# Four-level gated transformer block: keys padded by DMA, four heads a product, projections moved earlier, and expert rows turned by load

## The diff under test

The expert blocks are loaded turned, by a transposing DMA, and `turn_rows` and `gathered` go. The keys and values of level 3 are projected at the start of the attention of level 2, beside the gathers; their biases and the quantised weights are prepared during that attention's load and the feed-forward part of level 2. The loads of that part's weights are issued from inside the loop of the attention before it. In the attention of level 3 the keys, not the queries, are spread over a zeroed tile, by eight small DMAs a batch, and one product of 512 columns serves four heads. The two trips become one loop of 16 batches. Only the first group of four batches is normalised and quantised ahead of the loop; the other three are done inside it, stored to DRAM and loaded turned.

```diff
-            def gathered(j):
-                dve.wait_ge(m4_xt, j + 1)
-                if j >= 3:
-                    dve.wait_ge(m4_up, j - 2)
-                nc.vector.tensor_copy(m4_xg[j % 3], bank[0][:, 0:C].bitcast(BF16)).then_inc(
-                    m4_xgr, 1)
...
-            def turn_rows(j):
-                pe.wait_ge(m4_blk_in[j % 2], 16 * (j // 2 + 1))
-                if j:
-                    pe.wait_ge(m4_xgr, j)
-                for q in range(4):
-                    at = q * P // 2
-                    last = nc.tensor.transpose(bank[0][:, at:at + P // 2].bitcast(BF16),
-                                               m4_blk[j % 2][:, q * P:(q + 1) * P], identb[:, :])
-                last.then_inc(m4_xt, 1)
...
+                if j >= 3:
+                    sp.wait_ge(m4_up, j - 2)
+                sp.dma_start_transpose(m4_xg[j % 3].rearrange("p (q r) -> p q r", r=P),
+                                       dram["slots"][j * P:(j + 1) * P, :]).then_inc(m4_blk_in[j % 3], 16)
...
-            m2_pool_load(pool)
             for k in range(NPR + A2L):
+                if k == 10 * QP + A2L:
+                    m2_pool_load(pool)
...
+            a3_keys_scalar(act)
...
+            a3_keys_tensor(pe)
...
+            a3_key_load(sp)
...
+            pool.wait_ge(a2_st, 9 * H2)
...
+            a3_values_pool(pool)
...
+                        if m == 4 and g == 1:
+                            a3_weights_vector(dve)
...
+                    if g == 1 and m == 6:
+                        a3_weights_scalar(act)
...
+        a3_kT = wb[:, :]
+        a3_wk = stg[:, 0:512]
+        a3_wv = stg[:, 512:1024]
+        a3_w = stg[:, 1024:2048]
+        a3_diag = stg[:, 0:256]
+        a3_wb = stg[:, 512:1024].bitcast(BF16)
...
+        a3_kz = [c7(H3 * S) for _ in range(2)]
...
+        def a3_key_load(sp):
+            sp.wait_ge(m4_down, NB1)
+            sp.dma_start(a3_wk, dram["w3_kT"]).then_inc(load["k3"], 16)
+            sp.dma_start(a3_wv, dram["w3_vT"]).then_inc(load["k3"], 16)
+
+        def a3_keys_tensor(pe):
+            pe.wait_ge(load["k3"], 32)
+            for k in range(CK * NG):
+                o, g = k % 2, k // 2
+                if k >= 4:
+                    pe.wait_ge(a3["kr"], k - 3)
+                for c in range(CK):
+                    last = nc.tensor.matmul(bank[k % 4][:, :], a3_wk[:, c * C + o * P:c * C + (o + 1) * P],
+                                            ctxT[:, c * B * S + g * GT:c * B * S + (g + 1) * GT], start=c == 0,
+                                            stop=c == CK - 1)
+                last.then_inc(a3["kk"], 1)
+            for n in range(B // 2):
+                if n >= 4:
+                    pe.wait_ge(a3["kr"], CK * NG + n - 3)
+                for b in (2 * n, 2 * n + 1):
+                    for c in range(CK):
+                        last = nc.tensor.matmul(bank[4 + n % 4][:, (b % 2) * C:(b % 2 + 1) * C],
+                                                ctxT[:, c * B * S + b * S:c * B * S + (b + 1) * S],
+                                                a3_wv[:, c * C:(c + 1) * C], start=c == 0, stop=c == CK - 1)
+                last.then_inc(a3["kk"], 1)
+            pe.wait_ge(a3["kr"], CK * NG + B // 2)
+
+        def a3_keys_scalar(act):
+            for k in range(CK * NG):
+                o, g = k % 2, k // 2
+                act.wait_ge(a3["kk"], k + 1)
+                nc.scalar.activation(a3_kT[:, o * B * S + g * GT:o * B * S + (g + 1) * GT], bank[k % 4][:, :],
+                                     ACT.Identity, bias=col("bk")[:, o:o + 1]).then_inc(a3["kr"], 1)
+
+            va = a3_va.rearrange("p (b h v) -> p b h v", h=H3, v=A3V)
+            for n in range(B // 2):
+                act.wait_ge(a3["kk"], CK * NG + n + 1)
+                nc.scalar.activation(va[:, 2 * n:2 * n + 2, :, 0:HD3],
+                                     bank[4 + n % 4][:, :].rearrange("p (b h v) -> p b h v", b=2, v=HD3),
+                                     ACT.Copy).then_inc(a3["kr"], 1)
+
+        def a3_values_pool(pool):
+            pool.wait_ge(a3["kr"], CK * NG + B // 2)
+            va = a3_va.rearrange("p (b h v) -> p b h v", h=H3, v=A3V)
+            for b in range(B):
+                last = nc.gpsimd.tensor_tensor(va[:, b, :, 0:HD3], va[:, b, :, 0:HD3],
+                                               row("bv").rearrange("p (h v) -> p h v", v=HD3), ALU.add)
+            last.then_inc(a3["vb"], 1)
+
...
+        def a3_keys_in(sp, q):
+            sp.wait_ge(a3["kz"], q % 2 + 1)
+            if q >= 2:
+                sp.wait_ge(a3["s"], 4 * (q - 1) + 1)
+            kz = a3_kz[q % 2].rearrange("p (o r l) -> p o r l", o=2, l=S)
+            kT = a3_kT.rearrange("p (o s) -> p o s", o=2)
+            for r in range(P // HD3):
+                at = slice(r * HD3, (r + 1) * HD3)
+                sp.dma_start(kz[at, :, r, :], kT[at, :, q * S:(q + 1) * S]).then_inc(a3["kin" + str(q % 2)], 16)
+
+        def attn3_sync(sp):
+            sp.wait_ge(a2_pv, B * H2)
+            sp.dma_start(a3_w, dram["w3_qo"]).then_inc(load["wb"], 16)
+            f3_sync(sp)
+            sp.wait_ge(x_done[6], X_DONES[6])
+            sp.dma_start(a3_mask.rearrange("p (b l) -> p b l", l=S),
+                         dram["mask"].rearrange("b n l -> n b l")).then_inc(load["wb"], 16)
+            for q in range(2):
+                a3_keys_in(sp, q)
+            for q in range(2, 4):
+                a3_keys_in(sp, q)
+            for g in range(1, NG):
+                sp.wait_ge(a3["xb"], g + 2)
+                sp.dma_start(dram["xq3"][g].rearrange("b s c -> s b c"),
+                             xq3_b[g % 2].rearrange("p (b c) -> p b c", c=C)).then_inc(a3["xout"], 16)
+                sp.wait_ge(a3["xout"], 16 * g)
+                if g > 1:
+                    sp.wait_ge(a3["xin"], 64 * (g - 1))
+                for b in range(GB):
+                    at = (g * GB + b) * S
+                    sp.dma_start_transpose(xqT.rearrange("p (c s) -> p c s", c=CK)[:, :, at:at + S],
+                                           dram["xq3"][g, b]).then_inc(a3["xin"], 16)
+                for q in range(g * GB, (g + 1) * GB):
+                    a3_keys_in(sp, q)
+
...
-                def queries(q):
-
-                    dve.wait_ge(a3["qm"], i * NT3 + q + 2)
-                    dve.wait_ge(a3["s"], i * KT3 + max(4 * (q - 1), 0) + 1)
-                    for j in range(4):
-                        last = nc.vector.tensor_copy(a3_qz[q % 2][32 * j:32 * j + 32, j * 2 * C:(j + 1) * 2 * C],
-                                                     a3_qm[q % 2][32 * j:32 * j + 32, :])
-                    last.then_inc(a3["qz"], 1)
-
...
+                g = q // GB + 1
+                if g < NG and q % GB == 0:
+                    if j == 1:
+                        centred(g)
+                    if j == 2:
+                        ranged(g)
+                    if j == 3:
+                        levels(g)
...
-                def scores(k):
-                    q, j = k // 4, k % 4
-                    if j == 0:
-                        pe.wait_ge(a3["qz"], i * NT3 + q + 2)
-                        pe.wait_ge(a3["kst"], i * NT3 + q + 1)
-                    pe.wait_ge(a3["sm"], free_at(i, KT3, k, 4) + 1)
-                    for n in range(4):
-                        o = n // 2
-                        last = nc.tensor.matmul(bank[j][:, n * S:(n + 1) * S],
-                                                a3_qz[q % 2][:, (4 * j + n) * S:(4 * j + n + 1) * S],
-                                                a3_k[q % 2][:, o * S:(o + 1) * S], start=True, stop=True)
...
+            def scores(k):
+                q, j = k // 4, k % 4
+                if j == 0:
+                    pe.wait_ge(a3["qm"], q + 2)
+                    pe.wait_ge(a3["kin" + str(q % 2)], 128 * (q // 2 + 1))
+                pe.wait_ge(a3["sm"], free_at(0, KT3, k, 4) + 1)
+                o = j // 2
+                nc.tensor.matmul(bank[j][:, :], a3_qm[q % 2][:, o * S:(o + 1) * S],
+                                 a3_kz[q % 2][:, j * GT:(j + 1) * GT], start=True, stop=True).then_inc(a3["s"], 1)
```

More of the change, by code:

```diff
@@ L1622, in program @@
         m2_wd = c6w(MI2 * C, BF16)
[L1623 to L1627, removed]
+        c6s = carver(wc[:, WC - 1536:WC], 1536)
+        m2_sg = c6s(CK * SP2)
+        m2_su = c6s(CK * SP2)
+        m2_sd = c6s(2 * C)
+        c6a = carver(work[:, 0:2816], 2816)
+        m2_xb = c6a(CK * B * S, BF16)
+        comb2T = wq0[0:E2, 2048:4096]
+        comb2 = c6a(B * E2, BF16).rearrange("p (b e) -> p b e", e=E2)
+        r6 = [c6a(B * E2).rearrange("p (b e) -> p b e", e=E2) for _ in range(5)]
+        s6r = [c6a(B) for _ in range(3)]
+        c6 = carver(work[:, 7040:17408], 10368)
         m2_h = [[c6(GT, BF16) for _ in range(MI2)] for _ in range(2)]
@@ L1871, in attn3_pool @@
[L1871 to L1887, removed]
-                    for c in range(CK):
```

(226 more changed lines are left out.)

355 lines of the change are left out of this document (49 added, 306 removed).

## The computation

```python
def _layernorm(x, axis=-1, eps=1e-05):
    ...

# the feed-forward part of level 1 (8 experts, 2 for each row)
    mult, sel = _route(logits)
    combine = jnp.einsum('tk,tke->te', mult, jax.nn.one_hot(sel, E, dtype=x.dtype))
    h1 = jnp.einsum('th,eih->eti', x, w1)
    h3 = jnp.einsum('th,eih->eti', x, w3)
    act = jax.nn.silu(h1) * h3
    y = jnp.einsum('eti,ehi->eth', act, w2)
    out = jnp.einsum('eth,te->th', y, combine)

# the attention of level 3 (16 heads of 16)
    q = _w8a8_linear(x, wq, bq).reshape(B, N, H, D).transpose(0, 2, 1, 3)
    k = (cond @ wk.T + bk).reshape(B, L, H, D).transpose(0, 2, 1, 3)
    v = (cond @ wv.T + bv).reshape(B, L, H, D).transpose(0, 2, 1, 3)
    scores = jnp.einsum('bhnd,bhld->bhnl', q, k) * inv_sqrt_d + mask[:, None]
    attn = jax.nn.softmax(scores, axis=-1)
    o = jnp.einsum('bhnl,bhld->bhnd', attn, v)
    o = o.transpose(0, 2, 1, 3).reshape(B, N, C)
    return _w8a8_linear(o, wo, bo)

    ...
    x = x + jnp.tanh(g_ffn[1]) * _L1_ffn_ref(_layernorm(x, axis=-1), ...)
    x = x + jnp.tanh(g_xattn[2]) * _L2_xattn_ref(_layernorm(x, axis=-1), ctx_2048, ctx_2048, L2_xattn_gamma)
    x = x + jnp.tanh(g_ffn[2]) * _L2_ffn_ref(_layernorm(x, axis=-1), ...)
    x = x + jnp.tanh(g_xattn[3]) * _L3_xattn_ref(_layernorm(x, axis=-1), ctx_2048, mask_BxSxS2_ff0, ...)
    x = x + jnp.tanh(g_ffn[3]) * _L3_ffn_ref(_layernorm(x, axis=-1), ...)
```

## Baseline

| | us |
|---|---|
| median of three runs | 1439.7 |
| lowest and highest | 1438.42 and 1439.91 |
| the profiled execution: its time, its span | 1438.79, 1437.0 |
| TensorE busy | 940.2 (65%) |
| VectorE busy | 989.1 (69%) |
| ScalarE busy | 504.1 (35%) |
| GpSimd busy | 656.3 (46%) |

### Profiler output for the unedited kernel

The page is one execution under the profiler, slowest core; times in us unless marked ns, Lnnn a source line. Parts: engine busy times, 40 slices in busy tenths (PEclk is TensorE's granted clock), DMA queues, the critical chain, the costliest instruction groups (busy, mean ns, idle before and its releaser), DMA issues.

```text
span 1437.0 us, 20223 instructions
## 1 busy us (share of the span) xinstructions
PE 940.2 (65%) x6943; PEld 628.2 (44%) x6980; DVE 989.1 (69%) x1969; ACT 504.1 (35%) x953; POOL 656.3 (46%) x671
## 2 busy tenths in 40 slices
PE   1300355888403999960266666589968797895798
PEld 1100124666202666640043334224435797895455
DVE  6999886999621666637688886556656796895532
ACT  2310342000200444440266768222213564563421
POOL 3941532877353333337477778300003453444643
PEclk9555587999756999995555555699999898896799
DMA  9230020110022344435411110300000000000000
GB/s 359 91 103 0 19 70 0 45 45 15 1 75 97 101 147 148 144 128 180 104 41 32 36 36 4 117 1 0 1 0 1 1 1 1 1 2 0 1 30 30
DMA packets 53682, 79.27 MB, mean 55 GB/s; under 512 B 6096, under 2 KB 40144, under 8 KB 53072
## 3 DMA queue, kind: packets, MB, share of 16 engines
q1 hardware_dynamic: 44464, 62.32, 13.7%
q0 software_dynamic: 3504, 10.56, 2.6%
q10 hardware_dynamic: 5616, 5.11, 1.0%
HBM read 56.08 MB, written 24.05 MB: 56 GB/s over the span
## 4 chain that ended last, share of the span: by engine, by line
PE 38%; DVE 38%; POOL 9%; issue 7%; DMA 3%; ACT 3%; SPq 1%; DVEq 0%; ACTq 0%; POOLq 0%
PE bank L1153 7%; DVE work L1409 5%; PE bank L2382 4%; PE bank L1175 3%; PE bank L1771 2%; POOL work L708 2%; POOL expert_rows L1064 2%; DVE work L1986 2%; PE bank L1780 2%; DVE work L450 2%; DVE stats L209 2%; DVE xn L240 2%; DVE work L587 2%; PE bank L250 2%; DVE work L589 2%
## 5 line engine op out<-in xcount | busy, mean ns | idle before, releaser
L1069 POOL TENSOR_TENSOR wq<-stg,wq 128x512 bf16<-128x512 f32 x39 | 60.1, 1542 | 129.0 <-ACT wq L1121 129.0
L1409 DVE TENSOR_REDUCE work<-bank 128x2 f32<-128x512 f32 x128 | 82.0, 682 | 39.6 <-PE bank L1541 39.6
L1153 PE MATMUL bank<-work,stg 128*128 x448 | 104.7, 383 | 2.1 <-issue 1.1
L1346 POOL TENSOR_TENSOR xn<-work,xn 128x512 bf16<-128x512 f32 x64 | 80.2, 1276 | 36.9 <-ACT xn L1528 36.9
L1519 ACT ACTIVATE work<-bank 128x512 f32<-128x512 f32 x128 | 69.2, 594 | 77.9 <-PE bank L1562 77.9
L237 POOL TENSOR_TENSOR rstd<-veps,nhalf 128x4 f32<-128x4 f32 x32 | 33.2, 1080 | 132.9 <-DVE veps L228 122.4
L1004 DVE COPY stg<-bank 128x512 bf16<-128x512 bf16 x39 | 16.6, 425 | 108.1 <-PE bank L1139 108.1
L708 POOL TENSOR_TENSOR work<-ctxT 128x256 f32<-128x256 f32 x128 | 74.8, 612 | 27.3 <-PE bank L799 27.0
L1904 POOL TENSOR_TENSOR work<-work,a_c 128x512 f32<-128x512 f32 x64 | 65.8, 1042 | 45.4 <-DVE a_c L1989 45.1
L1541 PE MATMUL bank<-work 48*128 48x256 bf16 x256 | 39.0, 403 | 63.6 <-DMA work<-query_halves 33.7
L250 PE MATMUL bank<-ident,xn 128*128 128x128 f32 x160 | 32.4, 380 | 69.0 <-DVE xn L240 69.0
(11 more groups left out here) (331 smaller groups left out, 2688.1 us busy)
## 6 DMA issues: line engine op xcount, KB each, us to landing
stg<-in_experts SPq DMA_DIRECT2D x24, 512.0 KB, 3.6
xT<-in_keys SPq DMA_DIRECT2D x16, 512.0 KB, 4.1
expert_rows<-work SPq DMA_DIRECT2D x1, 4992.0 KB, 32.0
xT<-expert_rows SPq DMA_DIRECT2D x39, 128.0 KB, 2.0
expert_outs<-xn ACTq DMA_DIRECT2D x39, 128.0 KB, 1.9
key_halves<-xT SPq DMA_DIRECT2D x16, 256.0 KB, 4.2
work<-key_halves SPq DMA_DIRECT2D x16, 256.0 KB, 5.5
query_halves<-work SPq DMA_DIRECT2D x48, 64.0 KB
```

The source lines that it names most:

```text
L1069: nc.gpsimd.tensor_tensor(h[:, I1:2 * I1], m4_a[j % 2], h[:, 0:I1], ALU.subtract).then_inc(m4_lo, 1)
L1153: last = nc.tensor.matmul(bank[1 + 2 * (j % 2) + u][:, :], m4_xg[j % 3][:, (a * CK + c) * P:(a * CK + c + 1) * P], w[:, o:o + I1], start=c ...
L1346: nc.gpsimd.tensor_tensor(p[:, 2 * C:4 * C], a2_p[n % 4], p[:, 0:2 * C], ALU.subtract).then_inc(a2_lo, 1)
L1409: nc.vector.tensor_reduce(a2_nmax[b % 2][:, 2 * h:2 * h + 2], bank[n % 2][:, :].rearrange("p (q l) -> p q l", q=2), AX.X, ALU.max, negate= ...
```

## Timing with the edit

The kernel now needs 3.2% less time.

The kernel after takes 1393.49 us (median; 1389.87 to 1394.19) against 1439.06 us for the kernel before in the same job. The ratio is 0.9681 with a 95% interval of 0.966 to 0.9703, about 46 us less. The profiled executions span 1437.0 us before and 1392.2 us after.

The account below looks back on a forecast made before the run. In level 3's attention the prediction saw a preamble with little overlap, then a loop with VectorE and TensorE both nearly binding. Preamble 40, loop 26 and experts 9, less 6 of costs, gave 69 us: 1371 us, range 1346 to 1402.

Parts of the forecast that it names:

- about 40 us go ahead of the loop: Level 3's attention, preamble: of 55 us, projections and weights leave, an estimated 15 us stays, so 40 us go.
- The loop gives 26 us: Level 3's attention loop: 17 us from batches and about 19 from one pipeline filling and draining, less 10 for quantising.
- one filling and draining of the pipeline: Level 3's attention loop: one goes; 99.5 us a trip less 8 batches of 10 is about 19 us.
- The first term: Level 3's attention loop: a batch falls from 10.0 us to about 8.9, 17 us over 16 batches.
- The 1 us a batch: Level 3's attention loop, TensorE: 16 score products, 4.3 us a batch, lose weight loads, estimated at 1 us.
- 1.7 us of copies: Level 3's attention loop: the 20 query copies, 8.5 us over five batches, 1.7 us a batch, are saved.
- The second term: Level 3's attention loop: three groups quantised inside, about 5 us of VectorE each, of which 10 us are counted.
- The third term: Level 3's attention loop: projections waiting for rows stored and loaded turned; the prediction's sum has no entry for it.
- were to gain 9 us: Experts: TensorE loses 10.8 us of turning per 28 blocks, overlapped with neighbours; 9 us counted for 39 blocks.
- The way to slower: Experts: successive transposing loads take about 6.5 us a block against 4.6, ending near 1450 us; slower given 0.05.
- were to cost 3 us: Level 2's attention: projections land where TensorE is busy 8 of 75 us, delaying the first scores about 3 us.
- priced at 3 us: Level 2's feed-forward part: preparing weights inside it costs another 3 us.

## Looking back

### Why the prediction was right in direction and short on the loop

The kernel became 46 us faster, and the main cause is the stretch of level 3's attention ahead of its first score products: 58.2 us from the end of level 2 before, 19.9 us after, 38.3 of the 44.8 us between the two traces. With the projections of keys and values alone put back there, the kernel took 1413.4 us, by the ratios to the kernel before (0.9802 and 0.9681) 17 us more, and the stretch grew by 15.3 us. The other 23 us are by difference what else left it: the preparing of the quantised weights, and the wait of the first scores for three of four groups of rows. With VectorE's work on those three groups put in front of the loop again, but behind the first group's, the first score products still came 19.8 us after level 2; so it is enough that they don't wait for that work. No run here parts the 23 us further.

Point by point:

- The prediction said that about 40 us go ahead of the loop. It was 38.3.
- The step that failed is "The loop gives 26 us": 17 us from shorter batches and 19 from one filling and draining of the pipeline less, with 10 lost to the three groups of rows that are quantised inside. The loop gave 3.4 us. Three terms, of 9.0, 7.5 and 5.4 us, make 21.9 of the 22.6 us that are missing. By difference the filling and draining went about as forecast; no run tried it alone.
- The first term is the batch, forecast to fall from 10.0 to 8.9 us: where nothing disturbs it, it takes 9.46 us, and TensorE is busy for 10.00 of 10 us. That is 9.0 us over 16 batches. The 1 us a batch that wide score products were to save on weight loads isn't there: four products of 128 columns took 0.89 us before, and one of 512 columns takes 0.85 us, so four heads save 0.04 us and a batch 0.16 us. The other saving, 1.7 us of copies, was VectorE's, and TensorE, busy for 67.35 of 73 us before, had little idle time for it to remove.
- The second term is the quantising inside the loop, counted as 10 us. With VectorE's work for it left out, first to last score product take 153.4 instead of 170.9 us, so it costs 17.5 us, 7.5 more than counted. Undisturbed, VectorE is busy 8.97 of 10 us there, and a group brings over 5 us at once. TensorE runs dry three times, for 3.3 to 3.4 us, and behind the gap at the third group it works at a granted clock of 0.50 for 10 us.
- The third term was put at nothing: the wait of the projections for rows that go to DRAM and come back turned. With the quantising left out and this wait too, first to last score product take 148.0 us, 5.4 less than without the quantising alone. That is a difference of two traces; the times, 1372.94 and 1376.99 us, lie too close together to confirm it.
- A burst is not needed for the loss. With two of the groups cut into eleven pieces over nearly three batches first to last score product took 168.1 us, only 2.8 less. With all groups ahead of the loop, where VectorE had waited 9.5 us for the first scores, the kernel took 1383.41 us, by the ratios (0.9599 and 0.9681) about 12 less than with them inside.
- The experts, whose blocks are now loaded turned, were to gain 9 us, and the start of level 2's attention came 6.0 us earlier. The way to slower that the prediction named, turned loads of about 6.5 us a block, did not happen. No row stands behind the 6.5 us: the loads land in 3.1 us (2.0 us for the plain loads before), against about 4.4 us of TensorE for a block (8.76 us for two).
- The projections of keys and values, placed beside the gathers at the start of level 2's attention, were to cost 3 us by delaying its first scores. From the experts' last product to these scores it is 33.7 us before and 35.0 after, so the delay is 1.3 us. The stage as a whole gained 6.2 us, mainly for a reason outside the forecast: the weights of the next part (3 times 704 KB) kept the DMA engines busy for 90% of 13 us while 64 KB stores of queries had to pass, and one took 10.46 us. With only these loads moved in the kernel before, the time fell by about 5 us (ratio 0.9967).
- The weights of level 3, prepared inside level 2's feed-forward part, were priced at 3 us; the part grew by 9.0 us, 7.4 of it (32.5 to 39.9 us) in the very group of rows where VectorE makes them. TensorE waits 4.36 us behind them, as its timeline in the kernel after shows. That this work is the cause was not tried by itself.

```profile
973.88 0.88 PE L1758 MATMUL bank<-work 128*128 128x512 bf16 x3 [4.36 <-DVE work L1707]
```

That the time still came out inside the forecast's range, 1346 to 1402 us, owes something to luck: had level 2's attention lost the 3 us of the forecast instead of gaining 6.2, the kernel would have taken near 1402.7 us, an estimate by adding 9.2 us to 1393.49.

The Trainium skill says, in "TensorE: Matmul & The Clock Gate" under "HAM oscillation — how this bites in real kernels", that in a kernel whose TensorE waits long enough between its tiles the clock falls back and the next tile starts at the lower one. The trace agrees: a granted clock of 1.00 ahead of the first gap of 3.34 us, 0.50 in the 10 us behind it; behind the second gap of 3.34 us the lower clock was short, with 1.00 again from 1205 us on.

### What to carry to other kernels

Work that is moved into a loop is free only up to the idle share of the engine that does it in that loop: with VectorE at 8.97 of 10 us there was room for about 1 us in 10. Over the four batches of 9.46 us from one group to the next that makes about 3.9 us, an estimate, for a group of over 5 us. Where TensorE sets the pace, a gap can cost more than its length, since the lower clock can come behind it (17.5 us here, with three gaps of 3.3 to 3.4 us). Look for idle time of the same engine just outside the loop first, and keep bulk loads away from stretches in which small stores sit on the chain.

### What the runs showed of the hardware

One of VectorE's instructions took up to six times as long when GpSimd worked beside it. Timeline of VectorE and then of GpSimd in the kernel after:

```profile
1123.57 0.35 DVE L2044 TENSOR_SCALAR work<-work,a_c 128x256 f32<-128x256 f32 x1
...
1156.49 2.13 DVE L2044 TENSOR_SCALAR work<-work,a_c 128x256 f32<-128x256 f32 x1
```

```profile
1156.11 2.36 POOL L1957 TENSOR_TENSOR x<-x,wq 128x1024 f32<-128x1024 f32 x1
```

The same instruction takes 0.35 us once and 2.13 us beside a GpSimd addition of 2.36 us. It runs 16 times in either kernel. The two times after and the four times before that no GpSimd work overlapped it, it took 0.35 us; the other 26 times it ended 0.14 to 0.16 us after the GpSimd instruction that was running when it started, and took 0.60 to 2.15 us. The Trainium skill's "GPSIMD Engine Reference" (section "1. Specifications") says that GpSimd shares its interfaces to the on-chip memory with VectorE and that some forms of VectorE's instructions contend for them; these rows agree, though they don't show which interface it is, and no run here took the GpSimd work away.

The eight moves of 16 KB a batch that pad the keys show no sign of being a limit: their median landed in 1.8 us (from 1085 to 1240 us), and none of TensorE's gaps shown above ended on one.

```profile
work<-wb SPq DMA_DIRECT2D x107, 16.0 KB, 1.8
```
